# Self attention spread over the whole pass with its operands loaded by halves, and VectorE adding the mask for 11 of 32 score steps in layer 3

## The chip, the cores and the metric

The kernel runs on one core of a Trainium2 chip. The metric is the device time of one execution in microseconds (us), the median of several runs. Five engines work side by side: TensorE (PE in the rows: matrix products and transposes into PSUM; PEld is its weight load), VectorE (DVE), ScalarE (ACT), GpSimd (POOL) and SyncE (SP), which here only issues DMAs. Each works through its own list of instructions in order and waits on semaphores for the others.

## What is computed

Four transformer layers, one after the other, on x of 4 batches x 512 tokens x 128 channels, with 16 heads of width 8. Each layer is self attention, cross attention to 77 context tokens, and an MLP. Cut to what matters, with the details of layer 3 (the only one with a mask over the 512 tokens of self attention):

```python
def layer(x):                          # layers 0, 2, 3; x: (4, 512, 128)
    q, k, v = heads(norm(x) @ W_qkv)   # layer 3 also rotates q and k
    s = q @ k.T / sqrt(8)              # (4, 16, 512, 512)
    if layer_is_3: s = where(mask, s, finfo.min)
    x = x + gate * (softmax(s) @ v @ W_o)
    x = x + gate * cross_attention(norm(x), context)
    return x + gate * (act(norm(x) @ W_1) @ W_2)
# layer 1: self attention in shifted windows of 64, cross attention over the
# 16 largest scores of 77, and silu(a) * b in the MLP
```

## The kernel before

**Streams and passes.** The work on one pair (layer, batch) is cut into five streams: H (head: norm, q and k, their split into three bf16 parts, v), Y (ahead: scores only for each row's maximum), A (attention: transposed scores, exp, product with v), R (rest: out projection, cross attention) and M (end: second out projection, third norm, MLP). The 16 pairs, layer by layer, go through a pipeline of passes (`bodies`). In the pass whose R works on pair i, M works on pair i-1, A on i+1, Y on i+2 and H on i+3. A pass is called here by the layer and batch of its R: in pass (3,0) M works on (2,3), A on (3,1), Y on (3,2) and H on (3,3).

**What sets the order.** Each stream is a generator on each engine, cut by `yield` into steps. `places` gives every step of a stream a place in the pass, a number from 0 to 1, and `order_of` sorts the steps of all streams by place (ties in the order M, R, A, H, Y). All engines walk through this one list, so that it is the order of each engine's instructions. A has 33 steps (32 of scores, and one more for the last product with v), Y has 33 (32 of scores and one that turns the maxima), M has 9 or 11. PSUM is shared out by the same list (`PLAN`): ring P has two pairs of banks (A's scores, cross attention, the first MLP product), ring S three single banks (Y's scores and most transposes), ring O one. TensorE's `take` waits until the last reader of the buffer has let it go.

**The stacks.** Y and A read `qstack` and `kstack` (bf16, 8 column blocks of 512; rows 0 to 63 hold heads of one half, rows 64 to 127 of the other). H's parts go to DRAM (`parts_to_dram`, 6 DMAs) and come back stacked (`load_stacks`, 24 DMAs in two parts of 12, each counted in its own semaphore). There are two of each stack, so that `load_stacks` for H waits until A of the same pass, two pairs back, has done all its 16 products with v (`att_done`). On the same queue behind it stands `m_rows` (L555): it carries the negated maxima that Y found into rows 48 to 50 of the other `qstack`, and A of the next pass waits for it.

**One score step of A in layer 3.** Two matmuls make the scores of 1,024 columns in a pair of banks (L812), two more add the mask through the identity (L817), ScalarE takes the exp into `pt` (L1073), and every second step TensorE multiplies with v (L829). Y's score step is L720 on TensorE and, on VectorE, one maximum for each of two banks (L1578; in layer 3 L1575, which adds the mask as it goes).

**M's norm.** On VectorE `norm` takes statistics in one step (L1624, L1627); in the next it waits for GpSimd's root (L1333), makes four tiles (L1632), waits for TensorE's four transposes of them (`turn_z`, L657) and applies the affine form (L1462). TensorE's transposes stand in the same step of the list. In layer 1 each of four m1 steps has TensorE's product (L989), ScalarE's silu (L1158) and VectorE's product with it (L1836).

## Time and profile before

| | |
|---|---|
| median of 3 runs | 1897.94 us (1892.62 to 1898.46) |
| the profiled execution | 1899.75 us, of which the span from first to last instruction is 1897.7 us |
| busy in the span: TensorE / VectorE / ScalarE / GpSimd | 1509.1 / 1211.1 / 774.7 / 317.0 us |
| mean granted TensorE clock | 0.854 of full speed |

Durations below come from the one profiled execution. In a row of `windows` each engine has its busy time and count, then the granted clock of TensorE (1.00 is 2.4 GHz, 0.50 is 1.2 GHz) and the busy share of the DMA engines. The start of a pass is taken as the start of VectorE's copy at L1745, which R issues once a pass.

### The profile page before, as it was taken

The page shows a single profiled execution, that of the slowest core. Times are in us where ns is not written, and L with a number is a line of the kernel's source. Part 1 is how long each engine was busy: PE and PEld are TensorE (multiplying, and loading weights), DVE is VectorE, ACT ScalarE, POOL GpSimd, SP SyncE. Part 2 cuts the span into 40 slices and gives each one's busy share as a digit, 9 for nine tenths or more (in the row PEclk, how much of TensorE's full clock was granted, in tenths as well). Part 3 has the DMA queues.
Part 4 walks back from the last instruction along what each step waited for, and adds up shares of the span by engine and source line. Part 5 has one row for each costly group of instructions (what it writes and reads, how often), then busy time and mean ns, then how long its engine had stood idle before and what let it go on. Part 6 is the DMA issues. An engine that isn't in the chain of part 4 may idle for free.

```text
span 1897.7 us, 25851 instructions
## 1 busy us (share of the span) xinstructions
PE 1509.1 (80%) x9278; PEld 635.7 (33%) x9278; DVE 1211.1 (64%) x4079; ACT 774.7 (41%) x936; POOL 317.0 (17%) x397
## 2 busy tenths in 40 slices
PE   4877978786867677677877887878789798898966
PEld 3112233233535344343332323333232333323343
DVE  5987766524158677797698767767666665663141
ACT  0053536462325143232453553545444344454513
POOL 2001110102121314112112111111202102101020
PEclk8587879997989687785788997989999798898987
DMA  6102010000000002002002010020201002000000
GB/s 211 50 3 53 17 36 1 3 1 1 10 1 28 1 1 51 1 1 53 1 1 54 31 37 16 1 53 1 53 1 33 21 1 53 1 1 8 6 6 6
DMA packets 23366, 42.93 MB, mean 23 GB/s; under 512 B 5883, under 2 KB 16187, under 8 KB 22856
## 3 DMA queue, kind: packets, MB, share of 16 engines
q1 hardware_dynamic: 22664, 36.17, 7.1%
q10 hardware_dynamic: 576, 5.11, 0.7%
q8 instruction: 75, 1.23, 0.3%
q14 instruction: 51, 0.42, 0.1%
HBM read 30.18 MB, written 11.08 MB: 22 GB/s over the span
## 4 chain that ended last, share of the span: by engine, by line
PE 52%; DVE 27%; ACT 11%; issue 5%; POOL 2%; DMA 1%; SPq 1%; DVEq 0%; ACTq 0%; POOLq 0%
PE ps L829 8%; DVE mx L1578 7%; ACT ptc L1141 4%; PE ps L812 4%; PE ps L989 4%; PE ps L1000 4%; PE ps L720 4%; PE ps L817 3%; PE ps L916 2%; DVE ps L1575 2%; PE ps L905 2%; PE ps L843 2%; PE ps L657 2%; ACT pt L1073 2%; PE ps L670 2%
## 5 line engine op out<-in xcount | busy, mean ns | idle before, releaser
L1073 ACT ACTIVATE pt<-ps 128x1024 f32<-128x1024 f32 x384 | 386.4, 1022 | 470.8 <-PE ps L812 281.1
L1578 DVE TENSOR_REDUCE mx<-ps 128x1 f32<-128x512 f32 x512 | 321.4, 680 | 82.6 <-PE ps L720 81.6
L720 PE MATMUL ps<-kstack,qstack 48*128 48x512 bf16 x768 | 229.9, 445 | 51.4 <-DVE mx L1578 25.2
L1575 DVE CUSTOM_DVE_ANT_0 ps<-ps,smask 128x512 f32<-128x512 f32 x256 | 171.0, 715 | 79.0 <-PE ps L720 78.4
L829 PE MATMUL ps<-pt,vs 128*18 128x512 f32 x1536 | 220.5, 648 | 0.4 <-ACT pt L1073 0.4
L812 PE MATMUL ps<-qstack,kstack 51*128 51x512 bf16 x768 | 169.5, 418 | 38.7 <-ACT pt L1073 14.2
L720 PEld LDWEIGHTS ps<-kstack,qstack 48*128 48x128 bf16 x768 | 52.3, 96 | 272.9 <-issue 130.2
L1600 DVE TENSOR_REDUCE cmx<-ps 128x8 f32<-128x616 f32 x96 | 75.8, 795 | 79.2 <-PE ps L875 40.0
L1646 DVE RECIPROCAL mrden<-ps 128x32 f32<-128x32 f32 x32 | 11.4, 356 | 144.5 <-PE ps L843 144.5
L1674 DVE TENSOR_TENSOR x<-ps,x 128x512 f32<-128x512 f32 x48 | 33.2, 691 | 100.9 <-PE ps L1000 78.9
L916 PE MATMUL ps<-e,kwide 64*77 64x512 f32 x384 | 93.4, 603 | 3.8 <-ACT ptc L1141 2.4
L989 PE MATMUL ps<-gact,w 128*128 128x512 f32 x160 | 89.3, 687 | 7.3 <-DVE wmx L1600 4.7
L1314 POOL TENSOR_TENSOR e<-late,top 128x308 f32<-128x308 f32 x64 | 45.0, 703 | 278.1 <-DVE top L1703 278.1
L812 PEld LDWEIGHTS ps<-qstack,kstack 51*128 51x128 bf16 x768 | 38.5, 96 | 151.5 <-issue 56.6
L1141 ACT ACTIVATE ptc<-ps,kbias 77x1024 f32<-77x1024 f32 x64 | 67.5, 1104 | 50.4 <-PE ps L916 50.4
L875 PE MATMUL ps<-kwide,qT 32*128 32x308 f32 x384 | 74.7, 474 | 9.2 <-ACT gact L1163 5.8
L817 PE MATMUL ps<-smask,identb 128*128 128x512 bf16 x256 | 81.7, 402 | 0.0
L935 PE MATMUL ps<-ident,e 128*77 128x128 f32 x256 | 47.6, 317 | 33.2 <-DVE e L1726 32.7
L1000 PE MATMUL ps<-wm,gact 128*128 128x128 f32 x512 | 68.4, 297 | 5.8 <-issue 5.0
L1000 PEld LDWEIGHTS ps<-wm,gact 128*128 128x128 f32 x512 | 65.8, 212 | 19.7 <-issue 10.7
L1163 ACT ACTIVATE gact<-ps,cols 128x512 f32<-128x512 f32 x48 | 30.3, 683 | 94.8 <-PE ps L989 94.7
L1032 ACT ACTIVATE late<-ps 128x308 f32<-128x308 f32 x64 | 27.3, 428 | 101.5 <-PE ps L926 83.6
(244 smaller groups left out, 2413.1 us busy)
## 6 DMA issues: line engine op xcount, KB each, us to landing
qk_parts<-split SPq DMA_DIRECT2D x72, 128.0 KB
qstack<-qk_parts SPq DMA_DIRECT2D x48, 96.0 KB
kstack<-qk_parts SPq DMA_DIRECT2D x48, 96.0 KB
qstack<-qk_parts SPq DMA_DIRECT2D x48, 64.0 KB
kstack<-qk_parts SPq DMA_DIRECT2D x48, 64.0 KB
w<-in_w ACTq DMA_DIRECT2D x1, 1856.0 KB, 10.3
w<-in_w ACTq DMA_DIRECT2D x1, 1728.0 KB, 14.1
qstack<-qk_parts SPq DMA_DIRECT2D x48, 32.0 KB
```

What stands on the lines that cost most here:

```text
L720: pe.matmul(take(*key)[:, :], qstack[r:r + STACK_Q, j * N + t * P:j * N + (t + 1) * P], kstack[r:r + STACK_Q, j * N:(j + 1) * N], start=Tr ...
L812: mm = pe.matmul(pair[:, u * N:(u + 1) * N], kstack[r:r + STACK, col_ + kt * P:col_ + (kt + 1) * P], qstack[r:r + STACK, col_:col_ + N], s ...
L817: mm = pe.matmul(pair[:, u * N:(u + 1) * N], identb[:, :], smask[:, (TT + kt) * N:(TT + kt + 1) * N], start=False, stop=True)
L829: mm = pe.matmul(ob[o_r:o_r + VS, :], head_values(vs, (u * 2 + half) * HG + g, kt), pt[:, o_p:o_p + N], start=j % (2 * TT) == 0, stop=j % ...
L916: mm = pe.matmul(pair[0:LC, u * N:(u + 1) * N], kmax[p][half, r * LC:(r + 1) * LC], qmax[p][half, :], start=True, stop=True)
L989: mm = pe.matmul(pair[:, u * N:(u + 1) * N], wcol(l, "m1", chunk), moT, start=True, stop=True)
L1000: mm = pe.matmul(bank[:, t * C:(t + 1) * C], gact[:, c * N + t * P:c * N + (t + 1) * P], wm2[:, c * C:(c + 1) * C], start=c == 0, stop=c == 3)
L1073: act.activation(pt[:, o_p:o_p + 2 * N], bank_of(*key)[:, :], ACT.Exp, scale=SCALE)\
L1141: act.activation(ptc[0:LC, o_p:o_p + 2 * N], bank_of(*key)[0:LC, :], ACT.Exp, scale=SCALE, bias=by).then_inc(*emptied(*key))
L1575: dve.tensor_tensor_reduce(bank[:, :], bank[:, :], smask[:, t * N:(t + 1) * N], 1.0, TAKEN, ALU.add, ALU.max, m1).then_inc(*emptied(*key))
L1578: dve.tensor_reduce(m1, bank[:, :], AX_X, ALU.max).then_inc(*emptied(*key))
L1600: return dve.tensor_reduce(dst.rearrange("q (u h) -> q u h", u=2), s4.rearrange("q u (h k) -> q u h k", h=HG), AX_X, ALU.max)
```

## The change

1. **Places.** In layers 0, 2 and 3, A's 33 steps lie evenly from 0.0 on toward 0.96 (the last at 0.931) where they lay from 0.05 toward 0.86 (the last at 0.835). Y's lie from 0 toward 0.86 where it was 0.93. H's last step (v) lies at 0.98 where it was 0.9.
2. **Stacks by halves.** A works through column blocks g = 0 to 3 of both halves. Y now takes the blocks in the same order (`columns`), and `load_stacks` loads the blocks of g = 0, 1 in part 0 and of g = 2, 3 in part 1. Part 0 waits only for the first half of A's products; part 1 is issued after `m_rows` and waits for all of them. The number of DMAs and of bytes is the same, a row's run in SBUF is 2 x 1,024 columns where it was 2,048.
3. **M's norm and m1.** M gets one more step: tiles in one, transposes and the affine form in the next. In layer 1 each m1 product is followed by a step of its own, 0.012 of a pass later, in which VectorE does its product with silu's result.
4. **Mask.** In layer 3, score steps s = 1, 4, 7, ... 31 (11 of 32) leave out the two mask matmuls; VectorE adds the mask in place in PSUM, and ScalarE waits for that.

```diff
+def columns(part):
+    return [half * G + g for g in range(part * G // LOADS, (part + 1) * G // LOADS) for half in range(2)]
+def masked_by_vector(s):
+    return s % 3 == 1, s // 3 + 1
...
     yield from out_proj_uses()
     yield []
+    yield []
     yield [("S", ("nT",))]
-    yield from ([("P", ("m1", c))] for c in range(4 if l == 1 else 2))
+    for c in range(4 if l == 1 else 2):
+        yield [("P", ("m1", c))]
+        if l == 1:
+            yield []
...
-        return [-0.01] + spread(n - 1, 0.05, 0.86) if lb[0] == 1 else spread(n, 0.05, 0.86)
+        return [-0.01] + spread(n - 1, 0.05, 0.86) if lb[0] == 1 else spread(n, 0.0, 0.96)
...
-        return spread(n, 0.02, 0.35) if lb[0] == 1 else spread(n, 0.0, 0.93)
+        return spread(n, 0.02, 0.35) if lb[0] == 1 else spread(n, 0.0, 0.86)
...
-    return spread(n - 1, 0.45, 0.85) + [0.9]
+    return spread(n - 1, 0.45, 0.85) + [0.98]
...
                 if user:
-                    sp.wait_ge(att_done.sem, att_done.value(*user, ATT_PV[user[0]]))
-                sp.wait_ge(parts_out.sem, parts_out.value(l, b, 6))
+                    n = ATT_PV[user[0]]
+                    sp.wait_ge(att_done.sem, att_done.value(*user, n if user[0] == 1 else (part + 1) * n // LOADS))
+                if part == 0:
+                    sp.wait_ge(parts_out.sem, parts_out.value(l, b, 6))
...
                     parts_to_dram(*body["H"])
-                    load_stacks(*body["H"])
+                    load_stacks(*body["H"], 0)
                 if "Y" in body and body["Y"][0] in FULL:
                     m_rows(*body["Y"])
+                if "H" in body and body["H"][0] in FULL:
+                    load_stacks(*body["H"], 1)
...
+                        by_matmul = l == 3 and not masked_by_vector(s)[0]
...
-                        if l == 3:
+                        if by_matmul:
...
+                        if l == 3 and by_vector:
+                            act.wait_ge(st_masked.sem, st_masked.value(l, b, n_v))
+                        else:
+                            act.wait_ge(*is_full(*key))
...
+                            dve.wait_ge(*is_full(*key))
+                            dve.tensor_tensor(st, st, smask[:, (TT + kt) * N:(TT + kt + 1) * N].unsqueeze(1)
+                                              .broadcast_to([P, 2, N]), ALU.add).then_inc(st_masked.sem, 1)
...
+                if which == "M":
+                    yield
```

**TensorE at the joint of two passes.** The end of pass (3,0) and the start of (3,1), before. L916 and L905 are cross attention, L720 Y's scores, L676 H's v, L728 the turned maxima, L843 the first transposes of M, L958 the gates of R.

```order
L829 MATMUL ps<-pt,vs 18x512 x4
L720 MATMUL ps<-kstack,qstack 128x512 x2
L905 MATMUL ps<-ptc,vc 18x512 x8
L916 MATMUL ps<-e,kwide 77x512 x4
L720 MATMUL ps<-kstack,qstack 128x512 x2
L676 MATMUL ps<-w,yhT 128x128 x4
L728 MATMUL ps<-ident,mx 16x128 x4
L916 MATMUL ps<-e,kwide 77x512 x4
L905 MATMUL ps<-ptc,vc 18x512 x8
L843 MATMUL ps<-by_heads,oec 128x128 x4
L958 MATMUL ps<-w,condB 128x128 x3
```

The same place now (L835 is what L812 was, L840 the mask matmuls of L817, L852 was L829, L939 was L916, L928 was L905, L698 was L676, L866 was L843, L981 was L958).

```order
L939 MATMUL ps<-e,kwide 77x512 x4
L835 MATMUL ps<-qstack,kstack 128x512 x2
L840 MATMUL ps<-smask,identb 128x512 x2
L835 MATMUL ps<-qstack,kstack 128x512 x2
L852 MATMUL ps<-pt,vs 18x512 x4
L939 MATMUL ps<-e,kwide 77x512 x4
L852 MATMUL ps<-pt,vs 18x512 x4
L928 MATMUL ps<-ptc,vc 18x512 x8
L698 MATMUL ps<-w,yhT 128x128 x4
L866 MATMUL ps<-by_heads,oec 128x128 x4
L981 MATMUL ps<-w,condB 128x128 x3
```

Three steps of A now stand between the last products of cross attention, and v stands behind them; the second L835 has no L840 behind it, since VectorE masks that step.

**TensorE before M's transposes**, pass (3,1), before and now (L657 is now L679, L720 is L742):

```order
L720 MATMUL ps<-kstack,qstack 128x512 x2
L812 MATMUL ps<-qstack,kstack 128x512 x2
L817 MATMUL ps<-smask,identb 128x512 x2
L829 MATMUL ps<-pt,vs 18x512 x4
L720 MATMUL ps<-kstack,qstack 128x512 x2
L657 MATMUL ps<-ident,gact 128x128 x4
```

```order
L742 MATMUL ps<-kstack,qstack 128x512 x2
L835 MATMUL ps<-qstack,kstack 128x512 x2
L840 MATMUL ps<-smask,identb 128x512 x2
L742 MATMUL ps<-kstack,qstack 128x512 x2
L679 MATMUL ps<-ident,gact 128x128 x4
```

**VectorE at the same norm**, before (L1575 is a maximum of Y, and its second row reads it out; L1624 and L1627 here are the statistics of R's norm) and now (L1607 was L1575, L1663 and L1666 the statistics, L1671 the tiles of L1632, L1494 the affine form of L1462, L1654 the added mask):

```order
L1575 ISA mx 128x1
L1624 BN_STATS stat<-x 128x6 x4
L1627 BN_AGGR mv<-stat 128x2 x4
L1632 TENSOR_SCALAR gact<-x,mmv,mrstd 128x128 x4
L1462 TENSOR_SCALAR gact<-ps,affine 128x512
```

```order
L1654 TENSOR_TENSOR ps<-ps,smask 128x1024
...
L1607 ISA mx 128x1
L1671 TENSOR_SCALAR gact<-x,mmv,mrstd 128x128 x4
L1663 BN_STATS stat<-x 128x6 x4
L1666 BN_AGGR mv<-stat 128x2 x4
L1607 ISA ps,mx<-ps,smask 128x512
L1607 ISA mx 128x1
L1607 ISA ps,mx<-ps,smask 128x512
L1607 ISA mx 128x1
L1494 TENSOR_SCALAR gact<-ps,affine 128x512
```

The tiles of M's norm stand ahead of R's statistics and of the maxima of the Y step that TensorE issues just before its transposes.

## Rows read from the trace of the kernel before

**Rows 1.** The page, part 1: busy us of each engine.

```profile
PE 1509.1 (80%) x9278; PEld 635.7 (33%) x9278; DVE 1211.1 (64%) x4079; ACT 774.7 (41%) x936; POOL 317.0 (17%) x397
```

**Rows 2.** Windows, one a pass: (0,1), (1,2), (1,3), (2,1), (3,0), (3,2).

```profile
255.60:353.80 98.20, 81.62 (x498) 30.53 (x498) 64.39 (x133) 50.63 (x54) 11.32 (x16) 0.89 0.01 2
...
748.50:899.60 151.10, 111.71 (x720) 59.35 (x720) 122.75 (x553) 38.11 (x70) 27.04 (x34) 0.71 0.07 18
899.60:1039.70 140.10, 109.99 (x512) 44.68 (x512) 118.08 (x545) 67.22 (x96) 27.08 (x34) 0.81 0.07 18
...
1150.20:1257.00 106.80, 89.47 (x536) 34.53 (x536) 72.48 (x154) 51.39 (x54) 19.16 (x24) 0.88 0.09 24
...
1481.50:1601.20 119.70, 106.65 (x600) 37.56 (x600) 75.23 (x218) 52.07 (x54) 20.18 (x24) 0.90 0.08 21
...
1714.70:1810.80 96.10, 85.94 (x512) 31.73 (x512) 22.44 (x63) 52.21 (x55) 11.65 (x16) 0.95 0.01 5
```

**Rows 3.** Windows inside passes (3,0) (five rows), (2,1) and (1,3).

```profile
1481.50:1493.00 11.50, 9.69 (x36) 4.68 (x36) 7.63 (x27) 1.02 (x1) 4.14 (x6) 0.52 0.00 0
1511.00:1517.00 6.00, 6.00 (x24) 1.20 (x23) 3.19 (x9) 3.01 (x3) 2.50 (x3) 0.54 0.00 0
1541.30:1565.30 24.00, 23.40 (x126) 6.90 (x124) 20.18 (x58) 9.80 (x10) 2.53 (x3) 1.00 0.00 1
1565.30:1589.50 24.20, 23.50 (x168) 7.05 (x168) 12.79 (x34) 13.52 (x15) 9.75 (x10) 1.00 0.21 57
1589.50:1601.20 11.70, 6.89 (x44) 2.91 (x40) 5.37 (x14) 4.72 (x6) 0.00 (x0) 0.88 0.42 96
1203.60:1225.00 21.40, 19.68 (x116) 5.87 (x116) 19.06 (x39) 9.88 (x11) 3.18 (x4) 1.00 0.00 1
941.60:1025.70 84.10, 66.70 (x315) 25.06 (x315) 79.53 (x438) 47.36 (x75) 15.53 (x22) 0.84 0.04 10
```

**Rows 4.** Waits of TensorE in the whole span: us in total, times, longest.

```profile
PE ps L657 <- DVE gact L1632: 46.1, 16, 4.1
...
PE ps L905 <- ACT ptc L1141: 20.1, 16, 1.5
...
PE ps L676 <- ACT oec L1032: 9.9, 6, 1.7
```

**Rows 5.** Timeline of TensorE at M's transposes in pass (3,0): start, us.

```profile
1507.02 0.39 PE L720 MATMUL ps<-kstack,qstack 48*128 48x512 bf16 x2
1510.37 1.15 PE L657 MATMUL ps<-ident,gact 128*128 128x128 f32 x4 [2.96 <-DVE gact L1632]
...
1513.93 1.03 PE L817 MATMUL ps<-smask,identb 128*128 128x512 bf16 x2
```

**Rows 6.** Timeline of TensorE late in pass (3,0).

```profile
1579.41 0.39 PE L812 MATMUL ps<-qstack,kstack 51*128 51x512 bf16 x2 [0.35 <-ACT ptc L1141]
1579.73 0.60 PE L817 MATMUL ps<-smask,identb 128*128 128x512 bf16 x2
1580.27 0.39 PE L720 MATMUL ps<-kstack,qstack 48*128 48x512 bf16 x2
...
1581.35 1.05 PE L829 MATMUL ps<-pt,vs 128*18 128x512 f32 x8
1582.33 0.39 PE L720 MATMUL ps<-kstack,qstack 48*128 48x512 bf16 x2
```

**Rows 7.** Groups by line in the whole span: busy us, mean ns, idle before.

```profile
L1578 DVE TENSOR_REDUCE mx<-ps 128x1 f32<-128x512 f32 x512 | 321.4, 680 | 82.6 <-PE ps L720 81.6
...
L1600 DVE TENSOR_REDUCE cmx<-ps 128x8 f32<-128x616 f32 x96 | 75.8, 795 | 79.2 <-PE ps L875 40.0 <-PE ps L881 38.9
```

**Rows 8.** VectorE's wait for silu in layer 1's MLP.

```profile
DVE gact L1836 <- ACT gact L1158: 24.2, 15, 2.6
```

**Rows 9.** Timeline of SyncE's queue late in pass (3,0).

```profile
1579.04 3.75 SPq L536 DMA_DIRECT2D qk_parts<-split  x6
...
1597.67 0.57 SPq L562 DMA_DIRECT2D qstack<-m_parts  x2
```

More of the change, by code:

```diff
@@ L211, in places @@
     if which == "M":
-        return spread(n, 0.0, 0.42)
+        if lb[0] != 1:
+            return spread(n, 0.0, 0.42)
+        base = spread(n - 4, 0.0, 0.42)
+        first = n - 4 - 5
+        return sorted(base + [at + 0.012 for at in base[first:first + 4]])
     if which == "Y":
-        return spread(n, 0.02, 0.35) if lb[0] == 1 else spread(n, 0.0, 0.93)
+        return spread(n, 0.02, 0.35) if lb[0] == 1 else spread(n, 0.0, 0.86)
     if n == 0:
@@ L542, in load_stacks @@
                 if user:
[L543 to L553 removed]
+                    n = ATT_PV[user[0]]
+                    sp.wait_ge(att_done.sem, att_done.value(*user, n if user[0] == 1 else (part + 1) * n // LOADS))
+                if part == 0:
+                    sp.wait_ge(parts_out.sem, parts_out.value(l, b, 6))
+                g0, g1 = part * G // LOADS, (part + 1) * G // LOADS
+                for dst, parts in ((qstack, qk_dram[0]), (kstack, qk_dram[1])):
+                    src = parts.rearrange("i d (u v g t) -> (i d) u v g t", u=2, v=2, t=N)
+                    for u, (row, n) in product(range(2), ((0, 3), (3, 2), (5, 1))):
+                        r, first = u * HALF + row * HD, (3 - n if dst is kstack else 0) * HD
+                        sp.dma_start(dst[r:r + n * HD, :].rearrange("r (v g t) -> r v g t", v=2, t=N)[:, :, g0:g1],
+                                     src[first:first + n * HD, u, :, g0:g1]).then_inc(stack_in[part].sem, 16)
             def m_rows(l, b):
@@ L1150, in end @@
             def end(l, b):
-                for _ in range(4 + 2):
+                for _ in range(4 + 3):
                     yield
@@ L1338, in end @@
                 yield
-                for _ in range((4 if l == 1 else 2) + 1):
+                for _ in range((8 if l == 1 else 2) + 1):
                     yield
@@ L1615, in attention @@
                 else:
-                    for _ in a_uses(l, b):
+                    for s in range(2 * G * TT + 1):
+                        if l == 3 and s < 2 * G * TT and masked_by_vector(s)[0]:
+                            key = ("A", l, b, "st", s)
+                            kt = s // 2 % TT
+                            st = bank_of(*key)[:, :].rearrange("p (u q) -> p u q", u=2)
+                            dve.wait_ge(*is_full(*key))
+                            dve.tensor_tensor(st, st, smask[:, (TT + kt) * N:(TT + kt + 1) * N].unsqueeze(1)
+                                              .broadcast_to([P, 2, N]), ALU.add).then_inc(st_masked.sem, 1)
                         yield
```

26 lines of the change are left out of this document (12 added, 14 removed).

## The prediction

> **What bounds the kernel now.** First the busy shares of the page: TensorE is busy 1509.1 us of 1897.7, VectorE 1211.1 [rows 1]. A share over the whole span hides stages, so next the windows, one for each pass [rows 2]. In the layer-3 pass (3,0) TensorE works 106.65 us of 119.70 and VectorE 75.23. In (2,1) it is 89.47 against 72.48 of 106.80, in (0,1) 81.62 against 64.39 of 98.20. These passes go by TensorE. In (1,2) and (1,3), which hold layer 1's top-16 selection, VectorE has more than TensorE (122.75 and 118.08 us).
>
> Then finer windows [rows 3]. In (1,3) VectorE is busy 79.53 us of the 84.1 us from 941.6 on: it bounds there. In (3,0) and (2,1) it comes close in one fifth of the pass only, where H lies over Y: 20.18 of 24.0 us and 19.06 of 21.4. TensorE is full in the second half of (3,0) (23.40 of 24.0, 23.50 of 24.2) until A has ended; in the last 11.7 us it has only 6.89 us of work. The next pass starts with 11.5 us at a granted clock of 0.52, mostly 1.2 GHz. So a pass is a full middle between two thin ends, and A, which now lies in the middle alone, could fill them.
>
> Last the waits of TensorE [rows 4]: the largest, 46.1 us in 16 waits, one for each pair, is for the tiles of M's norm. Its timeline [rows 5] shows 2.96 us of idling. Behind it the mask pair at 1513.93 takes 1.03 us, where the one at 1579.73 takes 0.60 [rows 6]. The window from 1511 to 1517 has a granted clock of 0.54 with TensorE busy all 6.0 us [rows 3]: the wait is paid for a second time, by some 3 us of work done at 1.2 GHz.
>
> **The sum goes against 1899.75 us**, the profiled execution's own time (1897.7 of span and about 2 around it). The median of the runs shown, 1897.94, is 1.8 lower.
>
> **Term 1, M's extra step: -35 us.** Before, the tiles stand on VectorE behind the maxima of the last Y step and R's statistics, and TensorE's transposes stand right behind that Y step. Now the tiles come ahead of both, and TensorE has a Y step more between. The 46.1 us are 2.9 each. I count eleven pairs, those of layers 0, 2 and 3 without the very last one, whose pass has nothing else to do; layer 1's four lie in passes where VectorE is the bound or nearly so. That is 11 x 2.9 = 32 us; with half a microsecond left of each, 26. The low clock behind the wait costs 3 us a time, and I count it in three passes: 9. The step itself adds a place and no instruction. GpSimd's root and its bias addition stay behind the same signals. Bounds: 15 us (half of the waits come back as waits for the same tiles) and 50 (every low stretch goes too).
>
> **Term 2, A over the whole pass: -33 us.** One pair of A's score matmuls has a pitch of 0.43 us: from 1579.41 to 1580.27 there are two pairs, scores and mask. A product with v has 0.98 (1581.35 to 1582.33) [rows 6]. Of 33 steps two move ahead of 0.05 and four behind 0.835. The last tenth of the pass, where 4.8 of 11.7 us are idle [rows 3], receives the steps at 0.902 and 0.931 (one score step and two products with v, 2.4 us, as the order shows). They stand just where TensorE waits for cross attention's exps (L905, 20.1 us in 16) [rows 4]. H's v goes behind the last of these, which removes its own wait (L676, 9.9 us in 6), and the steps at the start fill 1.8 us of idling in 11.5 [rows 3]; for these together I take 0.9 us. So 3.3 us a pass, in the ten passes that hold an A of layers 0, 2 or 3, are TensorE-bound and aren't the prologue: (0,0) to (0,2) and (2,0) to (3,2). Bounds: 15 us, if the moved steps lengthen the ends as much as they shorten the middle in half of the passes, and 48, if all of the 4.8 us fill.
>
> The half loads are what allows this; they are costed at nothing. SyncE's queue now has only part 0 ahead of `m_rows`. Before, the parts' 6 DMAs start at 1579.04, 24 stack DMAs follow, and the maxima's last DMAs stand at 1597.67, 3.5 us before the pass ends [rows 9]. Now A's first step wants these rows 5% of a pass (6 us) earlier, but Y ends 7% (8 us) earlier and twelve DMAs have left the way, so they should land some 5 us before they are wanted. Part 1 (12 DMAs) is issued when A ends at 0.93 and wanted by Y in the middle of the next pass, 50 us later. If `m_rows` came late after all, each pass would start with a wait of 2 to 5 us on L835.
>
> **Term 3, the mask on VectorE: -9 us.** Removed are 44 mask pairs (11 in each of four pairs), 44 x 0.43 = 19 us of TensorE where its clock is full. The trace has no addition of 128x1024 in PSUM. The nearest rows are reductions out of PSUM: 0.680 us for 512 columns and 0.795 for 616 [rows 7], 1.1 ns a column more, so 1.25 us for 1,024. The bounds are 1.1 and 1.6 us (writing to PSUM as well may cost more). That is 44 x 1.25 = 55 us on VectorE, hidden where it idles: 44 of 120 us in (3,0) [rows 2]. What is not hidden is the latency: a pair of banks of ring P is now held for addition and exp, about 2.4 us and not 1.1. Where a masked step stands directly before cross attention, which takes both pairs, TensorE waits about one more microsecond, and ScalarE's exp comes later by as much. Behind the waiting addition stand Y's maxima, and behind them ring S. I take 2.5 us of new waits in each of four passes, 10 in all, between none and 5 each.
>
> The rows alone speak against this trade: 0.43 us of one engine for 1.25 us of another. The Trainium skill, "VectorE: DVE Perf Modes", section "The perf-mode tier table" with "Why PSUM operands drop a tier", says that an fp32 operand in PSUM gets no faster mode. By that rule (one column a cycle at 0.96 GHz, plus a fixed part) my estimate is 1.07 us or more a step, at least 47 us in all; the sum would not change.
>
> **Term 4, layer 1's MLP: -10 us.** VectorE waits 24.2 us in 15 waits for silu [rows 8], in passes where it is nearly the bound. Now other work stands between, in most steps one or two maxima; about 0.8 of 1.6 us is covered, of which I take 10 us in all. Bounds: 0 and 24.
>
> **Term 5, Y denser: +8 us.** Y's 64 maxima (0.68 us each [rows 7], 43.7 us) lie over 0.86 and not 0.93 of a pass. The fifth that is near VectorE's bound [rows 3] receives 0.2 x 43.7 x (1/0.86 - 1/0.93) = 0.8 us more, in ten passes. In layer 3 the masks put 2.3 x 1.25 = 2.9 us there too: 20.2 + 0.8 + 2.9 = 23.9 us of 24.0. So this fifth doesn't shrink with the others, which terms 2 and 3 allow for by their middling values.
>
> Sum: -26 - 9 - 33 - 9 - 10 + 8 = -79, so 1821 us for a profiled execution and **1819 us** for the median.
>
> **The rivals.**
> - *The clock stays up at the joints too.* Passes begin at 0.52 after a thin end, with TensorE busy 9.69 of 11.5 us [rows 3]. If the fuller end keeps 2.4 GHz, up to half of this work goes; VectorE's 7.63 us there leave about 3 us a pass to win. In nine passes that is 27 us: 1792. Against it: the last products of cross attention still wait for exps, and the gates' chain at the start stays serial. The Trainium skill, "TensorE: Matmul & The Clock Gate", section "HAM oscillation", describes gaps that throttle the array again and again; by it, closing the gaps gives this time.
> - *VectorE becomes the bound of the middle.* At 23.9 of 24.0 us it is at the edge. Then A's moved steps and the masks bring nothing, and only terms 1 and half of 4 remain, -35 - 5: about 1858. For it speaks (3,0)'s fifth; against it that VectorE idles 44 us in the same pass.
> - *The addition stalls ring P, and the kernel is slower.* If VectorE reaches each masked pair only behind a queue of four maxima (2.7 us), the pair is held 1.1 + 1.25 + 2.7 = 5 us against a step's 3.5 us. TensorE then waits about 2 us a step, 44 x 2 = 88 us in place of a gain of 9: 1819 + 9 + 88 = 1916. It decides from about 2 us a step. Against it: in (3,0) VectorE waits for Y's scores and not the other way round.
> - *Nothing shows*, if `m_rows` is late in every pass by 5 us and half of the terms fall away: within 0.3%, about what a measurement of this kernel can tell.
>
> **How the numbers follow.** The forecast gets 0.5, the clock rival 0.2, VectorE as the bound 0.2, the stall 0.06, no change 0.04. The predicted time is the forecast's. The range takes in the two rivals of its own sign with the bounds of term 3 and term 1: 1785 to 1862. Faster by over 0.3% has 0.9, the same 0.04, slower 0.06.
>
> **What would show it.** Term 1: TensorE's wait for M's tiles falls from 46.1 us to 15 or less, and the low clock behind it goes. Term 2: the last tenth of (3,0) has TensorE busy some 80%, and no pass starts with a wait for the maxima's DMA. Term 3: 44 rows of about 1.25 us on VectorE; in pass (3,0) TensorE has 4 to 5 us less work, and its waits for exps grow by 2 to 3 us. Term 4: the wait for silu halves. Layer-3 passes of 120 us become about 109, layer 2's of 107 about 100. The prediction is wrong if these come out as they were, if A's first step of a pass waits for a DMA, or if VectorE's busy share in the layer-3 passes passes 90%.

## The result: 2.1% slower, and the profile after

| | before | after |
|---|---|---|
| median of 4 runs each, same chip | 1897.98 us | 1938.17 us |
| ratio, 95% interval | | 1.0211 [1.0194, 1.0228] |
| span of the profiled execution | 1897.7 us | 1937.4 us |
| mean granted TensorE clock | 0.854 | 0.840 |

The forecast was 1819 us with a range to 1862. The page's part 1, after, against [rows 1]:

```profile
PE 1522.6 (79%) x9159; PEld 633.6 (33%) x9190; DVE 1257.8 (65%) x4123; ACT 781.1 (40%) x940; POOL 317.2 (16%) x397
```

TensorE has the 88 mask matmuls less, and is busy 13.5 us longer. To see why, the stretches of granted clock were laid over TensorE's rows. Before, it idles 388.6 us and works 434.7 us at 1.2 GHz; after, 414.8 and 509.3. Counting work at 1.2 GHz as half of its time, its work at full speed is 1291.8 us before and 1268.0 after. The difference of the spans is then 26.2 (idle) + 37.3 (half of the 74.5 us more at 1.2 GHz) - 23.8 (work) = 39.7 us. The three parts give the span by the way they are defined; they share the difference out and are no test of anything. In the trace after, the rows of 31 mask matmuls are missing (9,159 rows against 9,190 weight loads). Each leaves a hole of 0.2 us that counts as idle, 6.0 us in all (the last row on waits below). So idle time really grows by some 20 us and work falls by some 18, close to the 19 that term 3 wanted to save. The work saved is there, and waits and clock eat it and 40 us more. These three parts are used below for stretches and for other kernels.

Windows of one pass each, after: (0,1), (1,2), (1,3), (2,1), (3,0), (3,2), the columns as in [rows 2]:

```profile
260.10:361.20 101.10, 85.80 (x498) 30.40 (x498) 63.87 (x132) 51.23 (x54) 11.36 (x16) 0.88 0.02 4
748.90:899.90 151.00, 109.17 (x720) 59.40 (x720) 123.16 (x553) 40.88 (x72) 27.05 (x34) 0.73 0.06 17
899.90:1035.10 135.20, 102.50 (x512) 41.64 (x512) 118.05 (x544) 67.56 (x96) 27.08 (x34) 0.85 0.07 18
1149.50:1260.60 111.10, 96.45 (x536) 34.91 (x536) 71.37 (x154) 51.77 (x54) 19.19 (x24) 0.84 0.06 17
1501.80:1629.10 127.30, 104.22 (x570) 35.73 (x578) 87.23 (x228) 51.52 (x54) 20.18 (x24) 0.88 0.07 20
1757.40:1852.00 94.60, 78.92 (x483) 30.52 (x490) 35.64 (x74) 52.21 (x55) 11.68 (x16) 0.96 0.01 3
```

Pass (3,0) takes 127.3 us where the forecast was 109, (2,1) 111.1 where it was 100. In (2,1) TensorE issues the same 536 matmuls as before and is busy 7 us longer, at 0.84 instead of 0.88. Inside pass (3,0), after, in its tenths: the first, the sixth and seventh, the eighth and ninth, the last:

```profile
1501.80:1514.30 12.50, 10.15 (x45) 4.60 (x46) 10.55 (x32) 3.07 (x3) 4.16 (x6) 0.71 0.05 14
1565.50:1590.90 25.40, 21.91 (x92) 6.30 (x93) 21.13 (x51) 6.80 (x8) 2.53 (x3) 0.73 0.00 0
1590.90:1616.40 25.50, 20.43 (x151) 6.46 (x155) 17.13 (x41) 13.16 (x14) 9.73 (x10) 1.00 0.14 38
1616.40:1629.10 12.70, 10.29 (x65) 3.09 (x62) 2.72 (x6) 7.73 (x9) 0.00 (x0) 1.00 0.38 107
```

Against [rows 3] the joint is better, as forecast: the last tenth is busy 81% where it was 59%, and the pass's own first tenth has a clock of 0.71 where it was 0.52. What was full is worse: the sixth and seventh tenths fall from a clock of 1.00 to 0.73, and the two behind them from 23.50 busy of 24.2 us to 20.43 of 25.5. VectorE is busy 21.13 of 25.4 us in the sixth and seventh tenths, 83% where it was 84%, so the rival in which it becomes the bound of the middle did not come.

Waits of TensorE in the whole span, after (us in total, times, longest):

```profile
PE ps L742 <- DVE mx L1610: 37.2, 53, 4.0
...
PE ps L679 <- DVE on L1671: 30.7, 9, 5.9
...
PE ps L939 <- ACT pt L1103: 14.9, 21, 2.7
...
PE ps L679 <- DVE gact L1671: 10.6, 10, 4.0
PE ps L835 <- DMA qstack<-m_parts: 9.5, 2, 7.1
PE ps L928 <- ACT ptc L1171: 8.5, 14, 1.5
...
PE ps L840 <- issue: 6.0, 31, 0.3
```

Two of them before, for Y's maxima and for the tiles of R's norm (`on`):

```profile
PE ps L720 <- DVE mx L1578: 25.2, 47, 3.0
PE ps L657 <- DVE on L1632: 21.8, 10, 4.1
```

Of [rows 4], M's tiles went from 46.1 us to 10.6, cross attention's exps (L905, now L928) from 20.1 to 8.5, and v's wait (L676, now L698) is gone: the waits that the prediction set out to remove fell. Others grew: for Y's maxima from 25.2 to 37.2, for R's norm from 21.8 to 30.7, and in cross attention (L916, now L939) for A's exp `pt` from 0.5 to 14.9.

**A masked step.** All engines but the weight loads, pass (3,0), after (start, us, engine and line, idle before it and its releaser):

```profile
1564.68 0.39 PE L835 MATMUL ps<-qstack,kstack 51*128 51x512 bf16 x2
...
1565.20 0.87 DVE L1508 BATCH_NORM_STATS2 ystat<-x 128x6 f32<-128x128 f32 x4
1566.10 0.38 DVE L1512 BATCH_NORM_AGGREGATE ymv<-ystat 128x2 f32<-128x6 f32 x4
1566.39 0.77 DVE L1632 TENSOR_REDUCE cmx<-ps 128x8 f32<-128x616 f32 x1
...
1567.08 1.22 DVE L1654 TENSOR_TENSOR ps<-ps,smask 128x1024 f32<-128x1024 f32 x1
...
1567.22 0.39 PE L835 MATMUL ps<-qstack,kstack 51*128 51x512 bf16 x2 [1.93 <-DVE cmx L1632]
...
1568.07 1.63 PE L852 MATMUL ps<-pt,vs 128*18 128x512 f32 x8
...
1568.39 1.94 ACT L1103 ACTIVATE pt<-ps 128x1024 f32<-128x1024 f32 x2 [4.74 <-DVE ps L1654]
```

This step's scores are there at 1565.1. The addition starts at 1567.08, behind H's statistics and a cross-attention maximum, and the exp at 1568.39, 3.3 us after the scores. TensorE's own wait of 1.93 us here is for that cross-attention maximum (L1632), which stands ahead of the addition. The product with v right behind TensorE's wait takes 1.63 us where 1.05 is its time at full clock [rows 6]. Where cross attention follows a masked step, it is TensorE that stands still:

```profile
1607.00 0.38 PE L835 MATMUL ps<-qstack,kstack 51*128 51x512 bf16 x2
...
1607.20 0.70 DVE L1607 CUSTOM_DVE_ANT_0 ps<-ps,smask 128x512 f32<-128x512 f32 x1
...
1607.81 0.73 DVE L1607 CUSTOM_DVE_ANT_0 ps<-ps,smask 128x512 f32<-128x512 f32 x1
...
1608.46 1.27 DVE L1654 TENSOR_TENSOR ps<-ps,smask 128x1024 f32<-128x1024 f32 x1
1609.82 1.02 ACT L1103 ACTIVATE pt<-ps 128x1024 f32<-128x1024 f32 x1 [2.88 <-DVE ps L1654]
...
1610.90 0.66 PE L939 MATMUL ps<-e,kwide 64*77 64x512 f32 x2 [2.66 <-ACT pt L1103]
```

The scores are there at 1607.38. The addition comes behind the two maxima of a Y step, the exp behind the addition, and cross attention needs the banks that the exp frees.

### The profile page after: what moved, and what is told of

It reads as the page before. It is cut to its first block, busy times and chain, and to the rows that moved or that the text cites. A ratio compares the mean times of both kernels' runs of the same rounds, so it can differ in the third digit from the quotient of the medians.

```text
span 1937.4 us, 25703 instructions
## 1 busy us (share of the span) xinstructions
PE 1522.6 (79%) x9159; PEld 633.6 (33%) x9190; DVE 1257.8 (65%) x4123; ACT 781.1 (40%) x940; POOL 317.2 (16%) x397
## 4 chain that ended last, share of the span: by engine, by line
PE 47%; DVE 33%; ACT 11%; issue 5%; POOL 1%; DMA 1%; SPq 0%; DVEq 0%; ACTq 0%; POOLq 0%
DVE mx L1610 8%; PE ps L852 7%; PE ps L742 4%; PE ps L1026 4%; DVE ps L1607 3%; PE ps L835 3%; ACT ptc L1171 3%; PE ps L939 3%; ACT pt L1103 3%; PE ps L898 3%; PE ps L928 2%; DVE ps L1654 2%; PE ps L679 2%; DVE cmx L1632 2%; PE ps L1013 2%
## 5 line engine op out<-in xcount | busy, mean ns | idle before, releaser
L742 PE MATMUL ps<-kstack,qstack 48*128 48x512 bf16 x768 | 238.0, 456 | 72.3 <-DVE mx L1610 37.2
L852 PE MATMUL ps<-pt,vs 128*18 128x512 f32 x1536 | 233.0, 683 | 1.3 <-ACT pt L1103 1.3
L835 PE MATMUL ps<-qstack,kstack 51*128 51x512 bf16 x768 | 186.3, 432 | 38.5 <-DVE cmx L1632 16.4
L1607 DVE CUSTOM_DVE_ANT_0 ps<-ps,smask 128x512 f32<-128x512 f32 x256 | 171.0, 714 | 46.5 <-PE ps L742 45.8
L742 PEld LDWEIGHTS ps<-kstack,qstack 48*128 48x128 bf16 x768 | 52.9, 96 | 331.3 <-issue 148.4
L1632 DVE TENSOR_REDUCE cmx<-ps 128x8 f32<-128x616 f32 x96 | 75.8, 794 | 82.3 <-PE ps L904 44.2
L939 PE MATMUL ps<-e,kwide 64*77 64x512 f32 x384 | 99.5, 611 | 18.0 <-ACT pt L1103 14.9
L898 PE MATMUL ps<-kwide,qT 32*128 32x308 f32 x384 | 82.1, 516 | 22.4 <-ACT gact L1194 12.9
L1654 DVE TENSOR_TENSOR ps<-ps,smask 128x1024 f32<-128x1024 f32 x44 | 54.7, 1243 | 39.3 <-PE ps L835 39.2
L835 PEld LDWEIGHTS ps<-qstack,kstack 51*128 51x128 bf16 x768 | 39.2, 96 | 121.7 <-issue 39.1
L1058 ACT ACTIVATE late<-ps 128x308 f32<-128x308 f32 x64 | 27.3, 428 | 112.5 <-PE ps L949 100.9
L958 PE MATMUL ps<-ident,e 128*77 128x128 f32 x256 | 48.8, 323 | 28.9 <-DVE e L1767 28.1
L1274 POOL TENSOR_TENSOR x<-x,bias 128x512 f32<-128x512 f32 x48 | 61.5, 1281 | 35.2 <-DVE gact L1671 34.0
```

What stands on the lines that cost most here:

```text
L742: pe.matmul(take(*key)[:, :], qstack[r:r + STACK_Q, j * N + t * P:j * N + (t + 1) * P], kstack[r:r + STACK_Q, j * N:(j + 1) * N], start=Tr ...
L835: mm = pe.matmul(pair[:, u * N:(u + 1) * N], kstack[r:r + STACK, col_ + kt * P:col_ + (kt + 1) * P], qstack[r:r + STACK, col_:col_ + N], s ...
L852: mm = pe.matmul(ob[o_r:o_r + VS, :], head_values(vs, (u * 2 + half) * HG + g, kt), pt[:, o_p:o_p + N], start=j % (2 * TT) == 0, stop=j % ...
L898: mm = pe.matmul(pair[:, u * N:u * N + HG * LC], qT[group(g), t * P:(t + 1) * P], kblk[group(g), :], start=True, stop=not masked)
L939: mm = pe.matmul(pair[0:LC, u * N:(u + 1) * N], kmax[p][half, r * LC:(r + 1) * LC], qmax[p][half, :], start=True, stop=True)
L1607: dve.tensor_tensor_reduce(bank[:, :], bank[:, :], smask[:, t * N:(t + 1) * N], 1.0, TAKEN, ALU.add, ALU.max, m1).then_inc(*emptied(*key))
```

## The experiments

All are timed against the kernel before on their own chip; a ratio stands with its 95% interval. 1% is 19 us. The executions of one kernel lie up to 17 us apart (those of MP, below, go from 1884 to 1899), and each kernel has one profile, so that small differences are to be read with care. Kernels are named by what they hold: M (M's extra steps and the m1 steps), P (the new places), K (VectorE's mask); the changed kernel is MPK, and all of them load by halves.

### Each part alone, and each left out

The edits are the change's own lines, taken back or put in alone. For P they are these, for K the second piece, for M the `yield`s:

```diff
-        return ... spread(n, 0.0, 0.96)      # A
+        return ... spread(n, 0.05, 0.86)
-        return ... spread(n, 0.0, 0.86)      # Y
+        return ... spread(n, 0.0, 0.93)
-    return spread(n - 1, 0.45, 0.85) + [0.98]
+    return spread(n - 1, 0.45, 0.85) + [0.9]
```

```diff
-    return s % 3 == 1, s // 3 + 1
+    return False, 0
```

*No K (MP):* 

> The changed kernel with TensorE adding the mask in all 32 steps again; nothing else undone. Seen in the traces: the four passes with an A of layer 3 (from (2,3) to (3,2)) grew by 31.7 us together, with 10 us more of TensorE idling in three of them. Theory M (the mask in PSUM costs more than it saves, since VectorE's order holds the pair of banks): the time falls from 1938 by about 25 us to 1913, and the idling in these passes falls to some 13 us each. Theory P (the places alone are to blame, the mask is neutral): the time stays within 5 us of 1938 or rises by 9.

*No P (MK):* 

> The changed kernel with the old places of A (0.05 to 0.86), Y (to 0.93) and H's v (0.9); half loads, M's extra steps and the added mask stay. Theory P: in the layer-2 passes, which have no mask, the spread order made new low-clock stretches in the middle (12 to 17 us a pass more at 1.2 GHz); with the old places these go, and the time falls by 4 to 6 us in ten passes, 40 us, to about 1898. Theory M (the mask): it falls by less than 10 us. Mixed: 1915 to 1920.

*No M (PK):* 

> The changed kernel without M's extra steps (norm and layer 1's m1), all else kept. The prediction's term 1 says these are worth 35 us and term 4 ten: without them 1975 to 1985. Rival: TensorE's wait only moved (from 46.1 us for M's tiles to other waits for VectorE in the same part of the pass), so that leaving it out costs under 10 us: 1935 to 1948.

*Half loads alone:* 

> The kernel before with the half loads and the order of column blocks alone; old places, old M, mask by TensorE. Prediction: costed at nothing, so 1898 within 3 us. Rival: twice as many packets of 2 KB or part 1 behind m_rows delay something, 1905 or more, above all in the prologue, where A's first step waited 9.5 us for the maxima's DMA in the changed kernel and 6.2 before.

*M alone:* 

> Old places, all masks on TensorE, half loads, and M's extra steps (norm and m1). It is a_old_places without the added mask (1908.4), and a_mask_pe with old places (1893.3). By the passes of the traces (a_old_places gained 11.4 us in pass (1,2), 3 to 5 in six others): if the steps of M are what gains, 1878 to 1885. If their gain needs the new places: 1895.

*P alone:* 

> The new places of A, Y and H's v with half loads, all masks on TensorE, old M. Prediction's term 2 says 33 us less than before with term 5's 8 more: 1873. Rival from the traces: the new order gathers the steps of A, Y, R and H in the middle of a pass and brings new low-clock stretches there in layers 0 and 2 (12 to 17 us a pass), which eats what the filled ends give in layer 3: 1895 to 1910.

*K alone:* 

> The kernel before with half loads, and VectorE adding the mask at the 11 steps of each pair of layer 3; no other places, no extra steps of M. In the kernels with M's extra steps this edit cost 45 us (1893 to 1938) with the new places and 50 (1858 to 1908) with the old ones. Theory 1 (the held pair of banks and what stands behind it cost by themselves): +35 to +55 us here too, 1931 to 1951, ratio 1.018 to 1.029. Rival (M's extra steps brought VectorE and TensorE so close together that only then the additions hurt; before, they find slack): 0 to +15, ratio 0.999 to 1.008.

| kernel | median us | ratio | us against before |
|---|---|---|---|
| half loads | 1896.1 | 0.9987 [0.9977, 0.9998] | -2 |
| M | 1858.2 | 0.9792 [0.9774, 0.9810] | -39 |
| P | 1927.9 | 1.0162 [1.0139, 1.0186] | +31 |
| K | 1945.1 | 1.0254 [1.0213, 1.0295] | +48 |
| MP | 1893.3 | 0.9974 [0.9959, 0.9990] | -5 |
| MK | 1908.4 | 1.0061 [1.0044, 1.0078] | +12 |
| PK | 1945.7 | 1.0258 [1.0234, 1.0282] | +49 |
| MPK (the change) | 1938.2 | 1.0211 [1.0194, 1.0228] | +40 |

Half loads and K came out inside what was expected of them, and PK as its rival had it. M and MP were faster than any bound set ahead (1858 against 1878, 1893 against 1913), P was slower (1928 against 1910), and MK fell between its bounds.

The singles add up to -39 + 31 + 48 = +40, just what all three together do. That is luck in part. Two of the pairs add as well (MP -5 for -8, MK +12 for +9), but PK is 30 us below its sum of 79, and M on top of PK gains 8 us where it gains 35 to 39 elsewhere; these two cancel. A large part of the 30 us is not an effect of K's edit at all: up to pass (2,3) P and PK have the same list of instructions on every engine, and yet P comes to (2,3) at 1407.5 us in its profile and PK at 1389.9.

K's edit touches the passes from (2,3) on alone. There it costs, by the profiles, 45 us on the half loads, 44 on M, 51 on MP and 28 on P. P costs 31 us alone, 35 on M and 30 on MK, but only 1 on K. The slowdown is no accident of the combination: K is slower in every order tried, and P in three of four.

### Which of M's two edits gains

The norm's step without layer 1's m1 steps, and the m1 steps without the norm's.

> The kernel before, with half loads and M's norm in one more step (tiles in one, transposes and affine form in the next), without layer 1's extra m1 steps and without the other places. Both of M's edits together gave 0.9792 (-39 us). Theory 1 (my terms 1 and 4 were sized right): the norm's step brings most, 28 to 35 us, so 1862 to 1869, ratio 0.981 to 0.985. Rival (the passes gained 6.2, 11.2 and 3.2 us in layer 1 because of the m1 steps): the norm's step alone brings only 15 to 20 us, 1877 to 1882, ratio 0.989 to 0.992.

> The kernel before, with half loads and layer 1's extra m1 steps alone. Theory 1: -10 us, as term 4 has it, 1887, ratio 0.995, and the wait of VectorE for silu falls from 24.2 us to 12 or less. Rival: 15 to 20 us of the 39 are these steps', ratio 0.990 to 0.992.

The norm alone: 1861.3 us, 0.9814 [0.9799, 0.9829], -35 us. The m1 steps alone: 1896.1, 1.0002 [0.9990, 1.0014], nothing. In the first, TensorE's wait for M's tiles (L673 is what L657 was), 46.1 us in [rows 4], falls to 7.0, while that for R's norm tiles grows from 21.8 us to 39.7:

```profile
PE ps L673 <- DVE on L1662: 39.7, 15, 6.1
...
PE ps L673 <- DVE gact L1662: 7.0, 3, 4.0
```

By passes, the norm's step does not gain where term 1 counted. The eleven passes that it counted are 14 us shorter together; the four in which M works on layer 1, which it left out, are 17 us shorter; the prologue and (0,0), where M has no work, are 8 us shorter, of which the half loads alone give 3.5.

In the second, VectorE's wait for silu falls well below the 24.2 us of [rows 8]:

```profile
DVE gact L1873 <- ACT gact L1186: 9.1, 7, 2.4
```

and yet nothing is gained: pass (1,1) is 3.3 us shorter, but (1,3) is 7.2 longer, with 14.6 us more at 1.2 GHz and 1.8 us more idle.

### Where the places lose

Kernel P has the instructions of before in another order. Its profiled span is 32 us longer; by passes, the prologue to (0,1) +12, (0,2) and (0,3) -7, (1,0) and (1,1) +2, (1,2) and (1,3) +15, (2,0) +14, (2,1) and (2,2) +8, (2,3) to the end -12. Windows over (1,2) and (1,3), and of (2,0), first before, then P:

```profile
748.50:1039.70 291.20, 221.70 (x1232) 104.03 (x1232) 240.83 (x1096) 105.33 (x166) 54.12 (x68) 0.76 0.07 18
1039.70:1150.20 110.50, 89.25 (x540) 34.32 (x540) 76.35 (x158) 57.07 (x58) 14.28 (x20) 0.94 0.13 37
```

```profile
755.50:1061.80 306.30, 221.69 (x1232) 103.98 (x1232) 240.25 (x1096) 105.94 (x166) 54.09 (x68) 0.77 0.06 16
1061.80:1185.90 124.10, 102.21 (x540) 37.33 (x540) 76.56 (x159) 56.97 (x58) 14.28 (x20) 0.83 0.13 34
```

In (1,2) and (1,3) every engine is busy as long as before and all of the 15 us is idle time. One wait has grown there, TensorE's for Y's maxima (L720, then L735):

```profile
PE ps L720 <- DVE mx L1578: 14.1, 18, 3.0
```

```profile
PE ps L735 <- DVE mx L1598: 29.5, 21, 4.0
```

In (2,0) it is another thing: TensorE idles 21.9 us against 21.3, and the same 540 matmuls take 13 us more, since 38.6 us of them run at 1.2 GHz and not 8.4. The waits of 1.7 and 1.4 us at its end are down to 0.6 and 0.4, and in its middle stand seven of 1.2 to 2.0 us where seven of 0.7 to 1.4 were. The stretches at 1.2 GHz sum to 41 us, beginning at 0.04, 0.20, 0.31, 0.42, 0.53 and 0.73 of the pass; before they were three, 12.6 us, the longest (5.8 us) at the end. Each of the six begins at a wait of TensorE of 1.4 to 2.2 us or up to 2% of the pass behind it.

In the change itself (1,2) takes 151.0 us, as long as before; but in M it takes 139.9, so the new places cost 11 us there too, and M's gain hides them.

Y alone and A alone, each on M:

```diff
-        return ... spread(n, 0.0, 0.93)      # Y alone
+        return ... spread(n, 0.0, 0.86)
```

```diff
-        return ... spread(n, 0.05, 0.86)     # A (and H's v) alone
+        return ... spread(n, 0.0, 0.96)
```

> b_m_only (1858.2 us) with Y's places alone changed, toward 0.86 where it was 0.93. The three new places together cost 35 us on this base. By the traces pass (1,2), where A is of layer 1 and keeps its places, grew by 11 us, so that Y (or H's v) must be its cause. If Y's denser steps are the main cost: 1875 to 1893. If A's are: 1865 to 1870, with pass (1,2) 8 to 11 us longer.

> b_m_only (1858.2 us) with A's places (0.0 toward 0.96) and H's v at 0.98, Y kept toward 0.93. If A's places are the main cost, they bring the low-clock stretches in the middle of the layer-2 passes (11 to 13 us a pass more), and the time is 1875 to 1890. The prediction's term 2 said 33 us less: 1825. If the costs of Y and A add up, this one and m_y give 35 us together.

With Y: 1861.7 us, 0.9821 [0.9800, 0.9843], 3 us over M. With A: 1860.5, 0.9803 [0.9784, 0.9821], 2 us over M. Both lie far below the 1875 us and more that were expected of whichever is the main cause, and neither differs from M clearly (0.9792 [0.9774, 0.9810]). Together (MP): 1893, 35 over. Of the 38 us between the profiles of M and MP 15 lie in the prologue, which takes 171.8 us in MP's profile and 156.6 in M's; four kernels with MP's list in the prologue (the change, and the three of the next section) take 162.5 to 165.4 there. So part of the 35 may be that of the executions. Inside these small sums stand large terms of both signs: by the profiles, Y makes (1,2) 10.1 us longer and (2,0) 5.2, and (2,1), (2,3) and (3,0) shorter by 4.8, 4.7 and 3.2; A makes the prologue 5.1 us longer and (3,1) 5.8 shorter.

The last one moves A a little, in MP and in the change itself:

```diff
-        return ... spread(n, 0.0, 0.96)
+        return ... spread(n, 0.012, 0.96)
```

> The changed kernel with every mask on TensorE (1893.3 us, 0.9974), and A's first step at place 0.012 instead of 0.0, the last near 0.931 as before; so A's steps fall elsewhere against the steps of R, M, H and Y, and are as dense as they were to about 1%. Theory 1 (the 35 us that the new places cost come from A and Y being spread at all: A in the ends of the pass, Y denser): the time stays within 5 us of 1893. Rival (they come from which steps happen to stand next to each other in the list, as low-clock stretches that come and go by pass suggest): it moves by more than 8 us, in either direction, by different amounts in different passes.

> The changed kernel, with A's first step at place 0.012 instead of 0.0 and nothing else different. The same shift with every mask on TensorE took 12 us away (1893 to 1881). Theory 1 (the mask's cost is a sum of its own): 1921 to 1931, ratio 1.013 to 1.018. Rival (which steps meet decides what a masked step costs too, so that the two edits don't add): outside 1915 to 1937.

MP becomes 1881.4 us, 0.9927 [0.9901, 0.9954], 12 us less; the change becomes 1919.0, 1.0112 [1.0092, 1.0133], 19 us less. By the profiles MP is 17.0 us shorter, of which (3,0) gives 5.4, (2,2) 3.8, and (2,0) takes 4.8. The prologue gives 10.6 (30.8 us less of TensorE's work at 1.2 GHz, idle +2.4), but 6.4 to 9.3 us of that are MP's own slow prologue, since four kernels with its list there need so much less. In the change, where the prologue gets 1.8 us longer, the shift helps most in (3,1), (2,3) and (2,2), by 7.4, 5.6 and 3.8 us. So a part of P's cost is which steps stand next to each other, and not how far they are spread. The change's 1919.0 lies between the bounds of its two theories (1921 and 1915); K costs 38 us in the shifted order.

### What a masked step costs

Three kernels between MP and the change. In the first VectorE adds 2 x 512 columns in SBUF at the 44 places, and the exp doesn't wait for it; TensorE masks. In the second VectorE adds in PSUM as in the change, with TensorE masking too. The third leaves the mask out at the 11 steps, and the exp has a scale of 0 there; only its time is of use.

```diff
+  for spare in (mTw, neghot):
+      ins = dve.tensor_tensor(spare[:, :], w[:, 0:N], smask[...], ALU.add)
```

```diff
-  by_matmul = l == 3 and not masked_by_vector(s)[0]
+  by_matmul = l == 3
```

```diff
+  scale=0.0 if l == 3 and by_vector else SCALE
```

> All masks on TensorE (as a_mask_pe, 1893.3 us), and at the places of VectorE's 44 additions it waits for the same scores, but then adds two times 512 columns from SBUF into buffers that nobody reads; ScalarE doesn't wait for it, and the pair of banks is free as early as in a_mask_pe. It has VectorE's load and queueing without the held pair. If the held pair is what costs in mask_both (1928.9): 1893 to 1903. If it is VectorE's load in a full order: 1920 or more. The split tells the shares.

> The changed kernel with both: VectorE adds the mask in the 11 steps as now, and TensorE adds it there too (masked scores get it twice, which changes nothing after exp). Theory W: VectorE's addition costs the same 45 us, and TensorE's 19 us come back on top in part: 1940 to 1955, idling of the layer-3 passes still 22 us or more. Theory C: the dense matmuls restore the clock, low-clock time back to some 10 to 27 us a pass, 1915 to 1930.

> The changed kernel in which the 11 steps get no mask at all: TensorE leaves its two matmuls out and VectorE adds nothing; ScalarE's exp takes these steps with scale 0 so that nothing overflows. Compared with a_mask_pe (1893.3 us, all masks on TensorE). Theory W (what costs is the addition's place in VectorE's order and the pair of banks held meanwhile): 44 pairs x 0.43 = 19 us less, about 1874, and the low-clock time of the layer-3 passes stays as in a_mask_pe (10, 27, 10, 0 us). Theory C (with these dense matmuls gone TensorE's own work is thinner, and the granted clock falls): the low-clock time in these passes grows to the 31, 31, 44, 7 us of the changed kernel, and the time is 1890 or more.

Measured: 1907.8 (1.0062 [1.0047, 1.0077]), 1928.9 (1.0168 [1.0152, 1.0184]) and 1881.6 (0.9907 [0.9876, 0.9939]). The steps from MP are then +14 for VectorE's time (0.74 and 0.72 us at each of 44 places), +21 for the exp and the pair of banks that wait for the addition, and +9 for taking TensorE's mask matmuls away on top. From (2,3) on, the only part in which these lists differ, the profiles give +20, +21 and +10. The first and the third kernel fall between the bounds of their theories; the second is as theory C had it.

The last step should have given time back. By the passes (2,3) to (3,2) of the two profiles TensorE's work falls by 5 to 7 us a pass and its low clock grows by 20.5, 0, 27.3 and 7.1 us. Without any VectorE work the removed matmuls give 12 us back, not 19, and these four passes have 58 us at 1.2 GHz where MP has 48 and the change 113. So fewer matmuls alone do not bring the low clock; they do together with the waits for the additions. All of this is one order of the steps. Since a shift of A by 1.2% of a pass moves the time by 12 to 19 us, the 9 and 12 us say what happened in this order and no more.

Kernel K, with nothing else changed, shows the held banks most plainly. Waits of TensorE in the four passes in which A works on layer 3, (2,3) to (3,2), before and in K (L828 is L812, L932 is L916, L672 is L657):

```profile
PE ps L657 <- DVE gact L1632: 10.2, 4, 3.0
PE ps L905 <- ACT ptc L1141: 6.3, 5, 1.5
PE ps L812 <- ACT pt L1073: 5.9, 9, 1.3
```

```profile
PE ps L828 <- ACT pt L1093: 20.7, 19, 1.7
PE ps L672 <- DVE gact L1659: 14.9, 4, 4.1
PE ps L932 <- ACT pt L1093: 7.6, 8, 1.3
```

TensorE's waits for A's exps before it can use ring P, in these rows, go from 5.9 to 28.3 us. Passes (2,3) to (3,2) become 46 us longer: idle +39, half of the added low-clock work +29, work at full speed -23.

### A version that beats both

M with A's new places for three pairs only, and then Y's for seven more:

```diff
+  spread(n, 0.0, 0.96) if lb in ((0, 3), (3, 2), (3, 3)) else spread(n, 0.05, 0.86)
```

```diff
+  spread(n, 0.0, 0.86 if lb in ((0, 2), (0, 3), (2, 3)) or lb[0] == 3 else 0.93)
```

> b_m_only with A's new places only for the pairs (0,3), (3,2) and (3,3), whose passes (0,2), (3,1) and (3,2) were 4.1, 2.6 and 4.5 us shorter with the new places, and (3,3) 3.2: they have little or no work of Y and H beside A. All else as in b_m_only. If passes keep what they showed: 1858 - 14 = 1844. Rival: the gain of (3,1) needs Y's new places as well, 1850; or it hangs on the low-clock stretches falling elsewhere, 1858.

> The best kernel so far (1842.6 us, 0.9716: the kernel before with half loads, M's extra steps, and A's new places only for pairs (0,3), (3,2) and (3,3)), and Y toward 0.86 for pairs (0,2), (0,3), (2,3) and those of layer 3. In the kernel with Y's places alone seven passes were 22 us shorter by the profile (2.7, 2.2, 4.8, 2.2, 4.7, 3.2, 2.2 us). Theory 1 (a pass's time is set by its own list, and gains can be picked pass by pass): 1822 to 1830, ratio 0.961 to 0.965. Rival (what a pass gains from its places depends on how its neighbours leave the clock and the queues): no more than 6 us of it appear, 1837 to 1850, ratio 0.968 to 0.975.

1842.6 us, 0.9716 [0.9702, 0.9731], and 1838.1, 0.9692 [0.9677, 0.9707]. Both beat the kernel before and the change. The second was put together from seven passes that had been 22 us shorter with Y's places; of that 4 us appear, and the intervals just touch. Its idle time did fall, from 357 to 339 us, of which some 6 are the holes of 35 missing rows in the first trace, and its TensorE work at 1.2 GHz rose from 380 to 401.

## Why the prediction was wrong

**Term 1 (M's extra step, -35): the cause is right, the size is right by luck.** The wait falls from 46.1 to 7.0 us, and the norm alone gives -35. But the eleven passes that the term summed give 14 of it. The four of layer 1, counted at nothing since VectorE bounds there or nearly, give 17, so a wait of TensorE could be won there too; and 18 us of waiting came back at R's norm. In the change it falls to 10.6, under the 15 that was named; but with P and K in place all of M's edits give only 8 us (1945.7 to 1938.2). Timeline of TensorE at M's transposes in pass (3,0), after, against [rows 5]:

```profile
1526.80 0.38 PE L835 MATMUL ps<-qstack,kstack 51*128 51x512 bf16 x2
...
1531.43 0.39 PE L742 MATMUL ps<-kstack,qstack 48*128 48x512 bf16 x1 [0.97 <-DVE mx L1607]
1532.37 1.01 PE L679 MATMUL ps<-ident,gact 128*128 128x128 f32 x4 [0.55 <-DVE gact L1671]
1534.89 1.25 PE L742 MATMUL ps<-kstack,qstack 48*128 48x512 bf16 x2 [1.52 <-DVE mx L1607]
1535.54 1.03 PE L835 MATMUL ps<-qstack,kstack 51*128 51x512 bf16 x2
```

The 2.96 us have become 0.97, 0.55 and 1.52, two of them for maxima that now stand behind the tiles, and the low clock behind it is still there (1.03 us for L835 where it takes 0.38 at 1526.80).

**Term 2 (A over the whole pass, -33): this step failed.** A's places alone on M measure +2 us, and with Y's they cost time. It counted what the joint receives, and the joint did as it said: 81% busy, v's wait gone, (2,3) to the end 12 us shorter. It took the time that a pass loses in its middle as the time of the work that leaves it. Elsewhere the waits moved instead: (2,0) has the same idle time in other places and 13 us more of busy time at the lower clock. Together with term 5, for which -25 was forecast, it measures +30 to +35 (P alone, on M, and on MK), and +1 on K. The bound of 15 us was no bound below, since it left out that moved steps can put the middle at 1.2 GHz.

**Term 5 (Y denser, +8): counted in the wrong passes.** It priced the fifth of ten TensorE-bound passes. The maxima hurt where VectorE is the bound by [rows 2], in (1,2) and (1,3), which were left out: +15 us there in P, as the wait for them grows from 14.1 to 29.5.

**Term 3 (the mask, -9): this step failed too, +48 alone, +45 in the change, +18 on P.** The price of an addition was right, 1.25 us forecast:

```profile
L1654 DVE TENSOR_TENSOR ps<-ps,smask 128x1024 f32<-128x1024 f32 x44 | 54.7, 1243 | 39.3 <-PE ps L835 39.2
```

By the Trainium skill, "VectorE: DVE Perf Modes", section "Why PSUM operands drop a tier", such an operand gets no faster mode; the estimate by it was 1.07 us or more, and the trace's 1.243 agrees. What failed is the 10 us of new waits, "between none and 5 each". In K, waits and clock measure 39 + 29 us in four passes, 1.5 us for each masked step. The rival that the addition stalls ring P had the direction, the place (behind a queue on VectorE, before cross attention) and the signature (ring P's waits for exps), with a chance of 0.06. Its threshold was put at 2 us of TensorE's waiting a step and its total at 1916; the stall is smaller, 0.5 us a step by name (22.4 us in 44), and the rest came from Y's, M's and R's steps queued behind the additions, and from the clock. That these lie at 1.2 GHz because of the waits ahead of them is what the rows suggest and was not tried apart.

**Term 4 (m1, -10): the wait halved, the time did not come.** 24.2 us went to 11.5 in the change and 9.1 alone, and alone it gained nothing. VectorE's wait was removed, and the time of pass (1,3) went up by other waits and 14.6 us of low clock.

**Half loads at nothing: right**, -2 us. In pass (3,0) SyncE's last DMAs of the maxima start 7.4 us before the pass ends, against [rows 9]:

```profile
1621.72 0.56 SPq L582 DMA_DIRECT2D qstack<-m_parts  x2
1624.49 2.14 SPq L572 DMA_DIRECT2D qstack<-qk_parts  x6
```

The 9.5 us in two waits are 7.1 in the prologue and 2.4 at the start of (0,0); before they were 3.4 and 2.8 at the same two places. No later pass starts with a wait for them.

**The clock rival (1792)** needed fuller ends to keep the clock up. In (3,0) the start went from 0.52 to 0.71, and over the whole kernel work at 1.2 GHz grew from 434.7 to 509.3 us. The Trainium skill, "TensorE: Matmul & The Clock Gate", section "HAM oscillation", counts the extra time of such a stretch as half of its length. The runs agree: with this price the seven kernels whose traces hold all of the 9,278 matmuls that TensorE has when it adds every mask (before, half loads, MP, the norm's step, the m1 steps, the shifted MP and the second of the faster versions) come to 1291 to 1300 us of work at full speed, while their work at 1.2 GHz goes from 401 to 469 us.

**Left open:** why K costs 28 us in P's order and 44 to 51 in the other three of the table, and why kernels with one and the same list can differ by 9 us in the prologue and by 17.6 up to (2,3).

## What to carry to other kernels

Price a move in an interleaved list by what it does in every kind of pass: moved steps take waits along, and where TensorE falls to 1.2 GHz behind a wait, it costs itself and then half of the work done at that clock. An operation given from a busy engine to an idle one is no gain if it enters a chain that holds a shared buffer: ask how long the idle engine's queue is at that moment, not how idle it is over the pass. Test the parts apart; here one gained 39 us and two lost 31 and 48, and the sum hid that. Add a term up again pass by pass, even when its total is right. And look first at stretches in which two kernels have the same list: what differs there is no effect of the edit.
